# Attention products one step later in a two-batch transformer block, with the residual sums and one normalisation moved behind them

**Trace summary.** One profiled execution on the slowest core, in us unless ns is written; L12 is line 12 of the kernel. 1 busy time (PEld: TensorE's weight loads), 2 busy tenths in 40 slices (PEclk: granted clock), 3 DMA queues, 4 the chain that ended last, 5 costly groups with the idle time before them and its releaser, 6 DMA issues.

```text
span 296.8 us, 4825 instructions
## 1 busy us (share of the span) xinstructions
PE 291.6 (98%) x1720; PEld 258.6 (87%) x1720; DVE 220.3 (74%) x431; ACT 161.6 (54%) x272; POOL 142.7 (48%) x185
## 2 busy tenths in 40 slices
PE   8999999999999999999999999999999999999995
PEld 7898988999988998888888888889998999888885
DVE  4796768787689989778975687697768995946632
ACT  2665766763443448616933686656443445924920
POOL 3435837497776548049033141564263145325523
PEclk9999999999999999999999999999999999999999
DMA  6991163358654000461231023346676200041002
GB/s 210 376 375 33 33 181 103 110 161 255 171 196 141 2 1 2 128 192 35 73 107 35 3 70 116 99 135 157 205 222 188 88 0 4 21 122 53 18 0 73
DMA packets 23864, 33.36 MB, mean 112 GB/s; under 512 B 2464, under 2 KB 19616, under 8 KB 23840
## 3 DMA queue, kind: packets, MB, share of 16 engines
q1 hardware_dynamic: 23840, 33.05, 36.7%
HBM read 18.89 MB, written 13.63 MB: 110 GB/s over the span
## 4 chain that ended last, share of the span: by engine, by line
PE 66%; DVE 14%; ACT 6%; DMA 5%; issue 4%; POOL 2%; SPq 2%; DVEq 0%; ACTq 0%; POOLq 0%
PE a_ps L1411 9%; PE s_ps L210 8%; PE s_ps L212 7%; PE s_ps L211 7%; PE a_ps L210 7%; PE a_ps L212 7%; PE a_ps L211 6%; DVE nmax L956 5%; DMA f32s<-turned 4%; PE a_ps L1410 4%; ACT prob L713 4%; DVE pt_lo L950 3%; DVE t_ps L934 2%; SPq L397 2%; PE s_ps L1188 2%
## 5 line engine op out<-in xcount | busy, mean ns | idle before, releaser
L713 ACT ACTIVATE prob<-s_ps,nmax 128x1024 f32<-128x1024 f32 x32 | 35.7, 1117 | 48.8 <-DVE nmax L956 46.9
L956 DVE TENSOR_REDUCE nmax<-s_ps 128x1 f32<-128x1024 f32 x32 | 38.9, 1215 | 5.9 <-PE s_ps L212 5.9
L698 ACT ACTIVATE pt_hi<-t_ps 128x512 fp32r<-128x512 f32 x60 | 33.8, 598 | 16.3 <-DVE t_ps L934 10.1
L1411 PE MATMUL a_ps<-w_two,pt_hi 128*128 128x512 f32 x120 | 41.7, 396 | 0.0
L950 DVE TENSOR_TENSOR pt_lo<-t_ps,pt_hi 128x512 fp32r<-128x512 f32 x60 | 38.5, 683 | 2.6 <-ACT pt_hi L698 2.0
L210 PE MATMUL s_ps<-k_hi,q_hi 128*128 128x512 f32 x96 | 37.8, 394 | 0.0
L212 PE MATMUL s_ps<-k_hi,q_lo 128*128 128x512 f32 x96 | 37.5, 391 | 0.0
L211 PE MATMUL s_ps<-k_lo,q_hi 128*128 128x512 f32 x96 | 37.5, 391 | 0.0
L210 PE MATMUL a_ps<-v_hi,pt_hi 128*128 128x256 f32 x128 | 36.4, 285 | 0.6 <-DVE pt_lo L950 0.5
L212 PE MATMUL a_ps<-v_hi,pt_lo 128*128 128x256 f32 x128 | 35.8, 280 | 0.0
L211 PE MATMUL a_ps<-v_lo,pt_hi 128*128 128x256 f32 x128 | 35.7, 279 | 0.0
(11 more groups left out here) (179 smaller groups left out, 750.6 us busy)
## 6 DMA issues: line engine op xcount, KB each, us to landing
turned<-prob SPq DMA_DIRECT2D x72, 128.0 KB, 2.4
f32s<-turned SPq DMA_DIRECT2D x16, 512.0 KB, 3.7
xn<-turned SPq DMA_DIRECT2D x6, 512.0 KB, 3.2
w_raw<-w_t SPq DMA_DIRECT2D x2, 1024.0 KB, 12.2
turned<-xn SPq DMA_DIRECT2D x16, 128.0 KB, 2.4
out<-x_all SPq DMA_DIRECT2D x16, 128.0 KB, 1.7
x_all<-x SPq DMA_DIRECT2D x3, 512.0 KB, 9.5
wmod_raw<-wmod SPq DMA_DIRECT2D x1, 1024.0 KB, 8.9
```

The lines of the kernel that those rows point to most:

```text
L698: A(pt_hi[:, (u // 2) % 2, 4 * g:4 * g + 4, (u % 2) * P:(u % 2 + 1) * P], p_bank(b, u, g)[:, :].rearrange("p (t n) -> p t n", n=P), ACT.Co ...
L713: A(dst, src, ACT.Exp, bias=nmax[:, u:u + 1], accum_out=rsum[:, u:u + 1]).then_inc(exp_ready, 1)
L956: V.tensor_reduce(nmax[:, u:u + 1], s_ps[u % 2][:, :], AX.X, ALU.max, negate=True).then_inc(nmax_ready, 1)
L1411: last = M(o[:, :].rearrange("p (v n) -> p v n", v=2), gt_hi[:, c, n], w2_two[:, :, c, :], start=c == 0, stop=c == HC - 1)
```

**Starting point.**

- median time of 3 runs: 299.72 us (298.95 to 300.51)
- the profiled execution: 298.67 us, its span 296.8 us
- granted TensorE clock, mean: 0.999
- TensorE matmul (PE) busy: 291.6 us, 98%
- VectorE (DVE) busy: 220.3 us, 74%
- ScalarE (ACT) busy: 161.6 us, 54%
- GpSimd (POOL) busy: 142.7 us, 48%

**Computes.**

```python
# x is 2 batches x 1024 tokens x 256 channels; mod is a small product of c (2x256)
h = layernorm(x) * (1 + ca) + sa
Q, K, V = split(h @ c_attn_w + c_attn_b)             # 256 channels each
base_A  = softmax(Q[:, :, :128] @ K[:, :, :128].T * 0.25)
bias    = tanh((base_A @ V[:, :, :128]) * cam_gate) @ K[:, :, :128].T * 0.25 * layer_weight
context = softmax(Q @ K.T * 0.25 + bias) @ V
x = x + ga * (context @ c_proj_w + c_proj_b)
h = layernorm(x) * (1 + cb) + sb
x = x + gb * (gelu(h @ proj1.T + proj1_bias) @ proj2.T + proj2_bias)
```

**Change tried.** TensorE: `attend(b, 0)` to `attend(b, 3)` go from steps 11 to 14 to steps 12 to 15, so that step 15 has two, `attend(b, 3)` and `attend(b, 4)`. VectorE: `attn_gated` 0 to 2 and `tile_stats` 0 to 2 follow one step later; `attn_gated(b, 3)` stands in step 15, ahead of that step's row maximum, and in step 16 `tile_stats(b, 3)` comes before `attn_gated(b, 4)`. GpSimd: `attn_residual` 0 to 3 follow one step later; in step 15 the order is weight piece (block 0), `attn_const(b, 5)`, `attn_residual(b, 3)`, `inv_std(b, 2)`, `attn_residual(b, 4)`, where it was weight piece, `inv_std(b, 2)`, `attn_const(b, 5)`, `attn_residual(b, 4)`. Apart from that, `norm_apply(b + 1, 0)` goes behind the last of the eight `gelu_low`, from behind the seventh.

```diff
 # GpSimd
+                    if s >= 10:
+                        attn_const(b, s - 10)
+                    if s >= 12:
+                        attn_residual(b, s - 12)
                     if s == UNITS - 1:
                         inv_std(b, 2)
-                    if s >= 10:
-                        attn_const(b, s - 10)
-                    if s >= 11:
-                        attn_residual(b, s - 11)
+                        attn_residual(b, TH)
 # VectorE
                     if s == UNITS:
-                        attn_gated(b, s - T - 4)
                         tile_stats(b, TH - 1)
+                        attn_gated(b, TH)
...
                     if s == UNITS - 1:
+                        attn_gated(b, TH - 1)
                         row_max(b, s)
...
-                    if s >= T + 3 and s != UNITS - 1:
+                    if T + 4 <= s < UNITS - 1:
+                        attn_gated(b, s - T - 4)
+                    if s >= UNITS:
                         attn_gated(b, s - T - 3)
...
-                    if UNITS - TH <= s < UNITS - 1:
-                        tile_stats(b, s - UNITS + TH)
+                    if UNITS - TH < s < UNITS:
+                        tile_stats(b, s - UNITS + TH - 1)
...
-                    if n == HC - 2 and b + 1 < B:
+                    if n == HC - 1 and b + 1 < B:
                         norm_apply(b + 1, 0)
 # TensorE
-                    if s >= T + 3:
+                    if T + 4 <= s < UNITS:
+                        attend(b, s - T - 4)
+                    if s >= UNITS - 1:
                         attend(b, s - T - 3)
```

**Estimate beforehand.** TensorE, busy 98% of the span, was taken to bound the kernel. The sum was 299.7 + 2.7 (slip of unit 14's product) - 0.45 (down projection's gap closed) = 302.0 us, range 300.7 to 303.2.

**After the run.** Change in run time: +0.78%.

The changed kernel takes 301.81 us (median of 19 runs, 299.45 to 304.31) against 299.46 us before (19 runs, 298.48 to 300.62): 1.0078 times as long, 95% interval 1.0059 to 1.0096. Its profiled execution took 303.68 us, the slower end of its runs, with a span of 301.8 us and a mean granted clock of 0.989.

The account below looks back on a forecast made before the run.

Parts of the forecast that it names:

- The main cause: End of block 0's attention: tile 3's residual comes behind GpSimd's last weight piece, which waits for the last row maximum.
- The residual: Block 0, GpSimd: tile 3's residual, behind the weight piece and a constant, ends at 101.97 + 0.73 + 0.79 = 103.5 us.
- The low part of unit 14: Block 0, VectorE: behind tile 3's statistics, moments and one scaling, it ends between 106.3 and 106.9 us.
- The product of unit 14: Block 0, TensorE: began at 103.85 us, slips by about 2.7 us even with the first gap closed.
- What follows is TensorE back to back, so the slip stays: TensorE after block 0's delayed product: no later slack absorbs the slip of about 2.7 us.
- The clean price: Whole kernel: the slip of 2.7 us less 0.45 us for the down projection's gap, with no clock term.
- The sum: Whole kernel: 299.7 + 2.7 - 0.45 = 302.0 us.
- Both gaps: TensorE waits of 0.51 us (block 0 value product) and 0.45 us (down projection near 126 us) go, together about 1 us.
- the 0.45 us that the sum takes off for the normalisation: Down projection near 126 us: its 0.45 us wait goes when the normalisation stands behind the last low part.
- Block 1 should be even or gain a little: Block 1: no weight pieces on GpSimd, so even or a little gain; no size given.
- one way to a faster kernel: Block 0: row maximum some 2 us sooner, new wait under half a microsecond, 298.9 us; no separate chance given.

**Why the prediction was right, and which of its terms were off.**

The forecast was 302.0 us and the time is 301.81. The main cause is the one it named. In block 0 the residual of tile 3 stands behind GpSimd's last feed-forward weight piece, which itself waits for the last row maximum; VectorE idles 3.16 us for that residual, and TensorE 2.81 us for the low part of turned probabilities behind it. In ten of 19 runs a fall of TensorE's clock behind this wait adds to it. With that residual alone put ahead of the weight piece, and everything else of the change kept, the kernel took 298.95 us, 0.9986 of the time before (0.9963 to 1.0008). With that residual alone held back in the kernel before, it took 301.21 us, 1.0068 times as long (1.0044 to 1.0092).

Point by point:

- The residual was forecast to end at 103.5 us, from the end of the weight piece plus 0.73 and 0.79 us. It ended at 103.67. The low part of unit 14 was forecast to end between 106.3 and 106.9 us and ended at 106.34, the lower end, since the small addition that ends the moments took 0.17 us instead of 0.93 once GpSimd was idle beside it.
- The product of unit 14, which needs that low part, was forecast to slip by about 2.7 us; it slipped from 103.85 to 106.39, or 2.54 us.
- "What follows is TensorE back to back, so the slip stays" is the step that missed something. The slip stayed, but it was not the whole price. TensorE stood idle, and in ten of 19 runs it lost clock (mean granted clock 0.989 or 0.994; in the profiled one it came back at half clock), which costs 2.4 us more: median 302.8 us there against 300.4 in the other nine. With 22 matmuls whose result nobody reads put into the wait, all ten runs had a clock of 0.999 or 1.000, and the time was 300.49 us.
- The clean price was over-stated in turn. The sum had 2.7 - 0.45 = 2.3 us; at full clock the changed kernel is 300.40 - 299.46 = 0.9 us above the kernel before, and with the wait filled 1.0040 times its time, 1.2 us (0.6 to 1.8). So 302.0 hit the median by luck in its size: two errors, a missing clock term and a clean term too large by about 1 us, cancel. Where that 1 us goes wasn't settled: the residual held back alone in the kernel before does cost 2.0 us. The traces give a hint and no more. The low part of unit 14 ended 23.10 us after VectorE got the turned probabilities of unit 10, both in the changed kernel (83.24 to 106.34) and with the wait filled (84.03 to 107.13). Before, they came at 82.66; had they come then, the product would by this estimate have begun at 82.66 + 23.10 + 0.05 = 105.81 us, a slip of 2.0 us and not of 2.54. How much this arrival varies over the runs isn't recorded; the times of one kernel differ by up to 2.7 us.
- Both gaps closed as said: the 0.51 us at 85 us and the 0.45 us of the down projection. Neither gain reached the end where it was tried without the hold. With the normalisation alone moved, its stretch was 0.37 us shorter, but in block 1 TensorE then waited 0.45 us for turned probabilities that came no sooner (210.10 us, 210.02 before), and the total was the same (298.69 us, 1.0000, 0.9971 to 1.0028). With products, scalings, statistics and residuals one step later, but the weight piece behind the residual and the normalisation where it was, the ratio was 0.9993 (0.9967 to 1.0018). So the 0.45 us that the sum takes off for the normalisation is not shown as a gain of the whole by any run.
- "Block 1 should be even or gain a little" came near for the changed kernel, where TensorE reaches block 1 late, and was wrong in sign for the shift without the hold. From the second feed-forward half of block 0 to the down projection of block 1, TensorE took 260.11 - 133.36 = 126.75 us before, 127.06 us in the changed kernel and 260.59 - 132.66 = 127.93 us with the one-step shift alone, 1.2 us more than before. The forecast looked for GpSimd's weight pieces there and not at the scaling of tile 3, which the change puts behind the DMA of unit 13 while the next product needs the bank that it frees (a wait of 0.92 us in the trace of the shift alone).
- The forecast named one way to a faster kernel: VectorE would reach the last row maximum 2 us sooner, and the new wait would all but vanish. VectorE began it at 99.00 us, against 98.67 before: VectorE had idled 3.96 us for the turned probabilities of unit 10 until 83.24 us (82.66 before), and from there its work up to that maximum is much the same in both orders.

**What to carry to other kernels.**

Before an operation is moved one step later on one engine, read what stands ahead of it in that engine's order at the new place and what that waits for. Here an addition of 0.73 us inherited the wait for a row maximum and 1.9 us of weight splitting that had nothing to do with it. On a kernel whose TensorE is busy 98% of the time, price an idle stretch twice, its length and the slower clock that may follow it. A scaling moved one step later also frees its PSUM bank later, so a wait can open at a later product. A gap of under half a microsecond closed in one place is a gain only if what comes later is not waiting for something else: here the data of a DMA came no sooner, and the gain was gone.

**What the runs showed of the hardware that was not expected.**

- In the profiled run of the changed kernel an idle stretch of 2.81 us on TensorE was followed by a granted clock of 0.50 for some 7 us (mean clock 0.989); the mean clock fell in ten of its 19 runs, in eight of them only to 0.994. With the residual held back alone in the kernel before, where the wait was 1.59 us, it fell in none of six. The changed program thus has two groups of times, their medians 2.4 us apart. One of 12 runs of the kernel with the shift alone (0.994, 301.27 us) and one of ten with the normalisation alone moved (0.989, 302.38 us) fell too. The traces of these two kernels, which are of other runs, have no such wait, and none of the 44 runs of the kernel before beside the experiments fell. Why those two did was not tried.
- VectorE's addition of a constant to 128x4 elements took 0.93 us in the kernel before and 1.00 us with the weight piece behind the residual, while GpSimd split a weight piece beside it, and 0.17 us in the changed kernel, where GpSimd was idle. In both slow cases it ended 0.02 us after GpSimd's instruction (101.99 us against 101.97, and 101.94 against 101.92). The Trainium skill, "SBUF — State Buffer", Terms, states that VectorE and GpSimd arbitrate for one shared pair of ports, which is held for a full instruction while the loser is blocked; these durations and ends agree with that, but no run here separates it from another cause.
